# Third feed-forward of a four-layer gated network: its eight experts fed with slots sorted by expert

### What is the reference?

```python
router_logits = jnp.einsum('bsd,de->bse', residual, W_router)
router_probs = jax.nn.softmax(router_logits, axis=-1)
top_k_probs, top_k_idx = jax.lax.top_k(router_probs, TOP_K)
top_k_probs = top_k_probs / (jnp.sum(top_k_probs, -1, keepdims=True) + 1e-08)
one_hot = jax.nn.one_hot(top_k_idx, E, dtype=residual.dtype)
expert_weights = jnp.einsum('bsk,bske->bse', top_k_probs, one_hot)
gate = jax.nn.silu(jnp.einsum('bsd,edm->ebsm', residual, W_gate) + b_gate[:, None, None, :])
up = jnp.einsum('bsd,edm->ebsm', residual, W_up) + b_up[:, None, None, :]
hidden = gate * up
expert_out = jnp.einsum('ebsm,emd->ebsd', hidden, W_out) + b_out[:, None, None, :]
output = jnp.einsum('bse,ebsd->bsd', expert_weights, expert_out)
return output
# in the network:
x = x + jnp.tanh(g_ffn[2]) * _L2_ffn_ref(_layernorm(x), ...)
```

### What was edited?

Stage 6 no longer runs `add_gated_rows` and `experts`. `top_two_gates` is called with `blocks=39`: it also ranks each token among those that chose the same expert, rounds each expert's count up to whole blocks of 512 slots, and writes the expert of each of the 39 blocks as an integer. `sorted_experts`, a new function after the model of stage 8's `dispatched_experts`, does the rest. All weights are loaded into `nxT_all` at once. ScalarE reads the expert of a block into a register and copies that expert's weights (900 columns) and its table (130 columns) to fixed places; it also copies the transposed rows out of PSUM. There is no early copy of the answers: GpSimd waits for the last store before it gathers the answers. Its loops are unrolled.

```diff
--- before.py
+++ after.py
+SORTED = (2 * B * P - 8 + 8 * (TG * P - 1)) // (TG * P)
...
+def send_sorted_ahead(k, sp):
+    sp.dma_start(k.number[:, 0:TG * P], k.d["m3_number"][0:TG * P].partition_broadcast(P)).then_inc(k.tables_in.sem, 16)
+    sp.dma_start(k.upto[:, :], k.d["upto"]).then_inc(k.tables_in.sem, 16)
+    sp.dma_start(k.rows_dram.rearrange("(b s) c -> s b c", s=P), k.nx_all[:, :, :]).then_inc(k.rows_kept.sem, 16)
+    w = k.d["m2_all"]
+    E, _, W = w.shape
+    sp.dma_start(k.nxT_all[:, 0:E * W].rearrange("p (e m) -> p e m", e=E), w.rearrange("e p m -> p e m")
+                 ).then_inc(k.weights_in.sem, 16)
+
...
+def sorted_experts(k):
...
+    E, MC = 8, 2
+    BLK = TG * P
+    NB = SORTED
+    XS, YS, WS, CS, AHEAD = 4, 3, 3, 3, 4
+    AS, AB = 4, 8
+    NA = B // AB
...
+    w_all = k.nxT_all[:, 0:E * W].rearrange("p (e m) -> p e m", e=E)
...
+    w_now = free[:, 9 * BLK:9 * BLK + WS * W].rearrange("p (u m) -> p u m", u=WS)
...
+            @block.sync
+            def _(sp):
+                for n in range(NB):
+                    sp.wait_ge(y_in.sem, y_in.upto(n + 1))
+                    sp.dma_start(block_of(answered, n), y[:, n % YS, :]).then_inc(y_out[n % YS].sem, 16)
+
+            @block.gpsimd
+            def _(pool):
+                pool.wait_ge(k.rows_kept.sem, k.rows_kept.upto(1))
+                for n in range(NB):
+                    pool.wait_ge(found.sem, found.upto(n + 1))
+                    if n >= XS:
+                        pool.wait_ge(turned.sem, turned.upto(n - XS + 1))
+                    for t in range(TG):
+                        pool.indirect_dma_start(rows[:, n % XS, t * P:(t + 1) * P], None, k.rows_dram,
+                                                bass.IndirectOffsetOnAxis(ap=token[:, n, t:t + 1], axis=0)
+                                                ).then_inc(x_in[n % XS].sem, 16)
+                for s in range(YS):
+                    pool.wait_ge(y_out[s].sem, y_out[s].upto(len(range(s, NB, YS))))
+                for a in range(2 * NA):
+                    if a >= AS:
+                        pool.wait_ge(added.sem, added.upto(a - AS + 1))
+                    for i in range(AB):
+                        s = a % NA * AB + i
+                        pool.indirect_dma_start(answers[:, a % AS, i, :], None, answered,
+                                                bass.IndirectOffsetOnAxis(ap=k.slot[:, a // NA, s:s + 1], axis=0)
+                                                ).then_inc(picked[a % AS].sem, 16)
...
+                def look_up(n):
+                    pe.wait_ge(marked.sem, marked.upto(n + 1))
+                    if n:
+                        pe.wait_ge(found.sem, found.upto(n))
+                    for t in range(TG):
+                        mm = pe.matmul(k.ps[:, 1, t * P:(t + 1) * P], mark[:, n % 2, t * P:(t + 1) * P],
+                                       t_now[:, n % CS, 0:P], start=True, stop=True)
+                    mm.then_inc(looked.sem, 1)
...
+                def hidden(n, m):
+                    if m == 0:
+                        pe.wait_ge(xT_in.sem, xT_in.upto(n + 1))
+                        pe.wait_ge(w_in.sem, w_in.upto(n + 1))
+                    if n:
+                        pe.wait_ge(h_in.sem, h_in.upto(MC * (n - 1) + m + 1))
+                    for bank, at, made in ((2 + m, m * P, g_ps), (4 + m, (MC + m) * P, u_ps)):
+                        pe.matmul(k.ps[:, bank, :], w_now[:, n % WS, at:at + P], xT[:, n % 2, :], start=True,
+                                  stop=True).then_inc(made.sem, 1)
...
+                for n in range(AHEAD):
+                    look_up(n)
+                turn(0)
+                for n in range(NB):
+                    if n + 1 < NB:
+                        turn(n + 1)
+                    for m in range(MC):
+                        hidden(n, m)
+                        if n:
+                            down(n - 1, (2 * m, 2 * m + 1))
+                    if n + AHEAD < NB:
+                        look_up(n + AHEAD)
+                down(NB - 1, tuple(range(TG)))
...
+                def expert(n):
+                    return act.value_load(k.expert_of[0:1, n:n + 1], min_val=0, max_val=E - 1)
+
+                def take_table(n):
+                    if n >= CS:
+                        act.wait_ge(looked.sem, looked.upto(n - CS + 1))
+                    act.copy(t_now[:, n % CS, :], tables[:, ds(expert(n), 1), :].rearrange("p a c -> p (a c)")
+                             ).then_inc(t_in.sem, 1)
+
+                def take_weights(n):
+                    if n >= WS:
+                        act.wait_ge(y_in.sem, y_in.upto(n - WS + 1))
+                    act.copy(w_now[:, n % WS, :], w_all[:, ds(expert(n), 1), :].rearrange("p a c -> p (a c)")
+                             ).then_inc(w_in.sem, 1)
+
+                def take_rows(n):
+                    act.wait_ge(turned.sem, turned.upto(n + 1))
+                    if n >= 2:
+                        act.wait_ge(u_ps.sem, u_ps.upto(MC * (n - 1)))
+                    act.copy(xT[:, n % 2, :], k.ps[:, 0, :]).then_inc(xT_in.sem, 1)
...
+                for n in range(NB):
+                    if n + 1 < NB:
+                        take_weights(n + 1)
+                        take_rows(n + 1)
+                    for m in range(MC):
+                        i = MC * n + m
+                        act.wait_ge(g_ps.sem, g_ps.upto(i + 1))
+                        if n:
+                            act.wait_ge(h_in.sem, h_in.upto(i - MC + 1))
+                        at = 3 * MC * P + m
+                        act.activation(opened[:, m, :], k.ps[:, 2 + m, :], ACT.Silu,
+                                       bias=w_now[:, n % WS, at:at + 1]).then_inc(g_in.sem, 1)
+                    if n + AHEAD + 1 < NB:
+                        take_table(n + AHEAD + 1)
...
+                def mark_slots(n):
+                    dve.wait_ge(t_in.sem, t_in.upto(n + 1))
+                    if n >= 2:
+                        dve.wait_ge(looked.sem, looked.upto(n - 1))
+                    edge = edges[:, n % 2]
+                    link(dve.tensor_scalar(edge, t_now[:, n % CS, P:P + 2], float(-BLK * n), None, ALU.add))
+                    link(dve.tensor_scalar(under[:, n % 2], number[:, 0:BLK], edge[:, 1:2], None, ALU.is_lt))
+                    dve.scalar_tensor_tensor(mark[:, n % 2], number[:, 0:BLK], edge[:, 0:1], under[:, n % 2],
+                                             ALU.is_ge, ALU.mult).then_inc(marked.sem, 1)
+
+                def find(n):
+                    dve.wait_ge(looked.sem, looked.upto(n + 1))
+                    own = k.ps[:, 1, :].rearrange("p (t c) -> p t c", t=TG)
+                    link(dve.scalar_tensor_tensor(below[:, :, :], own[:, :, 0:P - 1], float(-BLK * n),
+                                                  bc(k.place[:, 9:9 + TG].unsqueeze(2), [P, TG, P - 1]), ALU.add,
+                                                  ALU.is_le))
+                    link(dve.tensor_reduce(count[:, :], below[:, :, :], X, ALU.add))
+                    link(dve.tensor_tensor(count[:, :], count[:, :], own[:, :, P - 1], ALU.add))
+                    dve.tensor_copy(token[:, n, :], count[:, :]).then_inc(found.sem, 1)
+
+                def close(n, m):
+                    i = MC * n + m
+                    dve.wait_ge(u_ps.sem, u_ps.upto(i + 1))
+                    dve.wait_ge(g_in.sem, g_in.upto(i + 1))
+                    if n >= 2 and m == 0:
+                        dve.wait_ge(y_ps.sem, y_ps.upto(n - 1))
+                    at = 3 * MC * P + MC + m
+                    dve.scalar_tensor_tensor(hid[:, n % 2, m, :], k.ps[:, 4 + m, :], w_now[:, n % WS, at:at + 1],
+                                             opened[:, m, :], ALU.add, ALU.mult).then_inc(h_in.sem, 1)
+
+                def take_answers(n):
+                    dve.wait_ge(y_ps.sem, y_ps.upto(n + 1))
+                    if n >= YS:
+                        dve.wait_ge(y_out[n % YS].sem, y_out[n % YS].upto(n // YS))
+                    row = w_now[:, n % WS, W - P:W]
+                    dve.tensor_tensor(y[:, n % YS, :].rearrange("p (t c) -> p t c", t=TG),
+                                      k.ps[:, 6 + n % 2, :].rearrange("p (t c) -> p t c", t=TG),
+                                      bc(row.unsqueeze(1), [P, TG, P]), ALU.add).then_inc(y_in.sem, 1)
...
+                mark_slots(0)
+                for n in range(1, AHEAD):
+                    mark_slots(n)
+                    find(n - 1)
+                for n in range(NB):
+                    if n + AHEAD - 1 < NB:
+                        find(n + AHEAD - 1)
+                    if n + AHEAD < NB:
+                        mark_slots(n + AHEAD)
+                    for m in range(MC):
+                        close(n, m)
+                    if n:
+                        take_answers(n - 1)
+                take_answers(NB - 1)
+                for a in range(2 * NA):
```

(226 more changed lines are left out.)

### What does the profiler show before the change?

How to read it: one execution, slowest core, us unless ns; L and a number is a source line. 1 busy time by engine, 2 the same in 40 slices (tenths; PEclk the granted TensorE clock), 3 DMA queues, 4 the chain that set the end, 5 groups by cost and what they waited for, 6 DMA issues and landing times. The chain is left out here.

```text
span 8368.3 us, 200460 instructions
## 1 busy us (share of the span) xinstructions
PE 6811.1 (81%) x74418; PEld 4553.2 (54%) x74418; DVE 5605.1 (67%) x13398; ACT 3718.0 (44%) x7567; POOL 1611.0 (19%) x3544
## 2 busy tenths in 40 slices
PE   1885999999999999934345778999979999999692
PEld 0443566555656555623234434777746656777572
DVE  6886676666676676779974388666664556666742
ACT  1442555555555555533332223666632226666420
POOL 0220333333333333311113100000000000000046
PEclk9996999999999999966665888999989999999896
DMA  1000000000000000000001000000000000000122
GB/s 38 1 0 16 2 3 3 2 3 2 2 2 2 3 3 2 2 9 0 0 10 35 1 4 11 2 2 2 2 9 6 4 2 11 2 2 2 48 92 84
DMA packets 73358, 89.56 MB, mean 11 GB/s; under 512 B 12371, under 2 KB 52566, under 8 KB 72054
## 3 DMA queue, kind: packets, MB, share of 16 engines
q1 hardware_dynamic: 64342, 61.34, 2.4%
q0 software_dynamic: 8192, 16.79, 0.8%
HBM read 53.86 MB, written 24.38 MB: 9 GB/s over the span
## 5 line engine op out<-in xcount | busy, mean ns | idle before, releaser
L814 DVE TENSOR_REDUCE ga_max<-ps 128x8 f32<-128x1024 f32 (+1 forms) x1152 | 1348.7, 1212 | 277.8 <-PE ps L612 269.4
L757 ACT ACTIVATE nx_all<-ps 128x1024 f32<-128x1024 f32 (+1 forms) x1152 | 1123.3, 1021 | 610.6 <-PE ps L645 604.5
L833 DVE TENSOR_TENSOR ga_turned<-ps,cols 128x512 bf16<-128x512 bf16 x576 | 398.5, 692 | 606.7 <-PE ps L619 606.7
L612 PE MATMUL ps<-ga_k,nx_all 32*128 32x128 f32 (+1 forms) x18432 | 694.1, 288 | 69.6 <-issue 49.1
L634 PE MATMUL ps<-nx_all,ga_k 32*128 32x512 f32 (+1 forms) x4608 | 672.6, 654 | 4.2 <-DVE ga_max L814 3.3
L612 PEld LDWEIGHTS ps<-ga_k,nx_all 32*128 32x128 f32 x18432 | 585.0, 191 | 165.5 <-issue 129.0
L539 POOL TENSOR_TENSOR nx_all<-ga_q,cols 128x512 f32<-128x512 f32 x576 | 586.6, 1039 | 311.0 <-ACT ga_q L764 311.0
L666 PE MATMUL ps<-nx_all,ga_v 128*18 128x128 f32 (+1 forms) x18432 | 637.5, 281 | 6.9 <-ACT nx_all L757 5.2
L751 ACT COPY ga_raw<-ps 128x256 f32<-128x256 f32 x576 | 214.3, 372 | 951.4 <-PE ps L674 949.1
L1145 DVE TENSOR_REDUCE wa_sums<-wa_p 128x4 f32<-128x480 f32 x512 | 332.3, 649 | 378.4 <-ACT wa_p L1088 378.4
L972 POOL COPY wa_xT<-nxT_all 128x512 f32 (+1 forms) x32 | 20.0, 624 | 2873.9 <-PE ps L1007 1582.5
(11 more groups left out here) (386 smaller groups left out, 13574.6 us busy)
## 6 DMA issues: line engine op xcount, KB each, us to landing
cv_h<-conv_rows SPq DMA_DIRECT2D x8, 1024.0 KB, 5.8
answered<-nx_all SPq DMA_DIRECT2D x32, 256.0 KB, 2.0
answered_early<-nx_all SPq DMA_DIRECT2D x28, 256.0 KB, 2.3
wa_w<-in_a_w SPq DMA_DIRECT2D x2, 2048.0 KB
kept_rows<-nx_all SPq DMA_DIRECT2D x1, 4096.0 KB, 17.6
nxT_all<-in_m_w SPq DMA_DIRECT2D x2, 2048.0 KB, 19.0
out<-x_all SPq DMA_DIRECT2D x8, 512.0 KB, 3.2
ex_w_next<-in_m_w SPq DMA_DIRECT2D x24, 128.0 KB
```

The source lines that it names most:

```text
L612: mm = pe.matmul(k.ps[:, SS + rg, j * nk:(j + 1) * nk], qm[rows, e % 2, j, t * P:(t + 1) * P], k_sb[rows, e % 2, t * nk:(t + 1) * nk], sta ...
L757: act.activation(pT[0:nk, s % 2, 8 * half:8 * half + 8, :].rearrange("p h n -> p (h n)"), k.ps[0:nk, at:at + 2, :].rearrange("p a n -> p ( ...
L814: dve.tensor_reduce(negmax[:, s % 2, 8 * half:8 * half + 8].rearrange("p (a h) -> p a h", a=2), k.ps[:, SS + 2 * half:SS + 2 * half + 2, 0 ...
L833: dve.tensor_tensor(turned[:, s % 2, :, :], bc(k.ps[:, SO, 256:320].bitcast(BF).unsqueeze(1), [P, 4, P]), bc(k.cols[:, 8:12].unsqueeze(2), ...
```

### What were the times without the change?

| | before |
|---|---|
| median of 3 runs | 8372.36 us (8364.34 to 8389.58) |
| profiled execution, its own time | 8370.17 us |
| span of its trace | 8368.3 us |
| TensorE (PE) busy | 6811.1 us, 81% |
| VectorE (DVE) busy | 5605.1 us, 67% |
| ScalarE (ACT) busy | 3718.0 us, 44% |
| GpSimd (POOL) busy | 1611.0 us, 19% |
| granted TensorE clock, mean | 0.901 |

### What did the forecast say?

TensorE was taken to bound the expert loops; 265 us of blocks, 34 more ahead and 170 behind make 469 us against 701, 232 us less, giving 8140 us, range 8095 to 8215.

### What happened to the run time?

Run time went down by 2.9%.

The kernel takes 8131.68 us (8128.25 to 8133.88, 4 runs) against 8374.29 us (8364.34 to 8389.58, 4 runs) before: ratio 0.9705, 95% interval 0.9688 to 0.9722. The prediction was 8140 us.

What follows compares the result with a forecast made beforehand.

Steps and rivals of the forecast that it cites:

- TensorE sets the block: Block loop of stage 6: old round plus 12 narrow matrix instructions, 5.4 + 1.2 = 6.6 us a block.
- The waits of 0.2 us a block: Block loop: engines close to each other may leave some waits, so 6.8 us taken, 39 blocks in 265 us.
- The old loop: Stage 6 before: 128 rounds at 5.48 us each, 701 us with weight switches, all of which goes.
- The strongest rival: Block loop: ScalarE's register reads or weight copy cost several us each; block 13 us, time 8380 us; chance of slower 0.03.
- The term that was mis-sized: ahead of the loop: Router to first expert product: 78 us, following stage 8's 68 plus block arithmetic and table copies; 34 us more than before.
- Behind the loop: After the last product: 128 exposed answer gathers at 1.25 us, 160 us, plus about 10 for last store, landing and addition.

### Why was the prediction right, and where it was off?

**Main cause.** The third feed-forward ran 128 rounds of 512 tokens (8 experts times 16 groups), with TensorE busy 195.95 of 200 us, at 5.43 us a round, 694.7 us. Sorted by expert, the same answers need 39 blocks at 6.5 us, 253.1 us. Of the 441.6 us that this frees, 22.3 go into ranking and sorting ahead of the loop and 165.8 into fetching the answers behind it. The rest, 253.5 us in the trace, is the gain; the medians show 242.6 us. In the traces the difference, 11.6 us, lies outside the changed part, almost all of it in stages whose code is the same; their start scatters by up to 18 us between profiles of kernels with equal code there.

**TensorE sets the block.** The prediction priced a block by TensorE's instructions: the old round plus 12 narrow ones for look-up and transposition, 6.6 us, 6.8 with some waits. It measured 6.5 us with TensorE busy in 150 of 150 us. With 8 of the 36 matrix instructions left out it fell to 5.67 us. With ScalarE's weight copy (0.94 us) and its register read taken out it stayed at 6.5 us. The waits of 0.2 us a block that were added in case were not there, so 39 blocks took 253.1 us and not 265. The old loop was priced too long as well, at 5.48 us a round and 701 us against 694.7, so about half of this error cancelled.

**The strongest rival.** The way to a slower kernel, a block of 13 us, was a ScalarE burdened by register reads and weight copies of several us each. A register read with its copy of 130 columns follows the one before at an interval of 0.65 us, of which 0.30 is the copy, and the weight copy takes 0.94 us. ScalarE was busy 2.9 us in a block; with about 0.35 us for each of two register reads, which are not counted as busy, that is an estimated 3.6 us, where 4 to 5 were supposed (for four passes over a block's columns; the code has three).

**The term that was mis-sized: ahead of the loop.** The prediction said 34 us more between router and first product, of which 10 us for block arithmetic and table copies on top of what stage 8 needs. It measured 69.2 us against 46.8, that is 22.3 more by the unrounded times. The model for it was right, and its sizes were off: the old stage's part was read as 44 us where it is 46.8, and the addition was too large. Stage 8, the last feed-forward, which works on sorted slots already, needs 67 us for this part (7889.64 to 7956.89 us before), so the eleven small operations that count blocks and the table copies cost 2 us net, not 10. Operations that stage 8 alone has (a capacity test and an offset) fall away against them; how the 2 us divide was not measured. The gain was under-estimated by 12 us here and by 10 us in the loop and behind it. That the measured time still came out only 8 us under the predicted one is partly luck: 11.6 us of the stage's gain do not show in the span.

**Behind the loop.** Predicted: 128 gathers at 1.25 us plus 10 us, 170 us; measured: 167.3 us. Each gather keeps GpSimd busy 0.946 us, and 0.30 us pass until the next (38.7 us over 127 of them), 160 us in all; the first starts 3.5 us after the last product ends, and the last landing and its eight additions take another 4 us. GpSimd never waited for a landing, and the transfer engines were busy 0.18 of the time. With the gathers replaced by 16 plain transfers of the same bytes, issued by SyncE in the order in which they lie, the stretch from last product to stage 7 shrank from 167 to 41 us; so neither the bytes nor the additions set it. The Trainium skill says on its page DMA: Bandwidth & Descriptors, in the section Measured (HBM→SBUF, 128 partitions, SWDGE, issued from GpSimd), that transfers under 64 KB are dominated by their descriptors; a gather here is of 64 KB, the edge of that rule. The traces point the same way, 52 GB/s at 1.25 us each against 221 GB/s for transfers of 512 KB from SyncE, but what they show is the price of GpSimd's issuing, and not what a descriptor costs.

**The blocks beyond 32.** With 32 in place of 39 blocks the loop took 45.9 us less, 6.6 us a block, and the stage 43.2 us less. The 39 are a fixed cost: the count, which covers the worst rounding of the experts' counts to whole blocks, is built into the unrolled loop. How many of the last seven this input fills was not measured.

### What carries over to other kernels?

A dense loop over experts that is bound by TensorE can be priced before it is rewritten: count the matrix instructions of a new block, take the time of wide and narrow ones from two loops of the same trace, and add what is exposed at both ends. Here the ends took back 188 of 442 us, and 160 of that was 128 transfers issued one by one from GpSimd, which nothing overlapped. Look at such a stretch before working on the loop. To start it earlier helps only as far as GpSimd has time: in the loop it is taken 5.2 of 6.5 us of each block, so by estimate 39 blocks leave room for some 50 of the 160 us. Stage 8, which starts its gathers early from a copy, starts them 22 us before its last product ends (8198.8 against 8220.7 us in the kernel before) and still has 140 us of them behind it. Fewer or cheaper issues might go further; neither was tried. Register-driven copies cost nothing where their engine has slack, as ScalarE has here.

### What did the runs show of the hardware?

- An indirect transfer of 128 rows of 512 bytes keeps GpSimd busy 0.946 us, with 0.30 us to the next; 128 of them in a row keep the transfer engines busy 0.18 of the time.
- Where the answers came by plain transfers, additions of 128x128 lasted 0.342 us each, but 128 in a row without a wait took 33.69 us, one every 0.263 us: neighbouring instructions of VectorE overlap, so that a mean duration times a count overstates such a run.
- With TensorE idle in the gathering stretch its granted clock stood at 0.50, the lower level of 1.2 GHz. In the kernel after, the first block's eight wide instructions took 4.67 us, at a granted clock of 0.50 in the ten microseconds before and 0.89 in those that hold them; in the loop, at 1.00, four of them took 1.88 us. No extra time from this was seen behind the stage: stages 7 and 8 took 1475.9 us against 1473.2, within the scatter of the other kernels' profiles (1470.5 to 1477.7).
